# Expert stage: first layer computed transposed, from a VectorE copy of W1, with relus on ScalarE and VectorE

## The diff under test

The product of the first layer swaps its operands: the weights are now stationary and the transposed rows moving, so that the hidden tile comes out transposed in two PSUM banks, 128 hidden units by 128 rows each. The two transposes of the hidden tile and the first VectorE bias go. The bias of the first layer, now one value per partition, is stored as two further columns of W1 (258 columns for each expert) and is applied with the relu. VectorE copies the expert's 258 columns into one of four places, three tiles ahead of their use. ScalarE does the relu of the first half for all tiles and of the second half for odd tiles; VectorE does the second half for even tiles. The lags become 0, 2 and 4. Several waits that were left out in the steady steps are now made in every step. One load of `b1` rows for each expert goes away.

```diff
-    LAST_LAG_A, LAST_LAG_B, LAST_LAG_C = 7, 6, 17
+    LAST_LAG_A, LAST_LAG_B, LAST_LAG_C = 7, 4, 17
-        hb = [cb(EH) for _ in range(2)]
+        w1t = [cb(WS) for _ in range(4)]
...
+            def hidden(b, p, q, done):
+                A.activation(hT[p][:, q * P:(q + 1) * P], PS[:, 2 + 2 * q + p, 0:P], ACT.Relu,
+                             bias=w1t[b % 4][:, EH + q:EH + q + 1]).then_inc(s[done], 1)
             def step_b(t):                                        # ScalarE
-                if (b := t.at(4)) is not None:
-                    p = t.par(4)
+                if (b := t.at(2)) is not None:
+                    p = t.par(2)
                     act.wait_ge(s["hT_mm"], b + 1)
-                    wait_edge(act, t, s["y_mm"], b - 1)
-                    A.activation(hT[p], PS[:, 4 + p, 0:EH], ACT.Relu).then_inc(s["hT_cp"], 1)
+                    wait_free(act, s["y_mm"], b - 1)
+                    hidden(b, p, 0, "hT0_made")
+                    if p == 1:
+                        hidden(b, p, 1, "hT1_odd")
                 if (b := t.at(0)) is not None:
                     act.wait_ge(s["xsT_mm"], b + 1)
-                    wait_edge(act, t, s["h_mm"], b - 1)
+                    wait_free(act, s["hT_mm"], b - 1)
                     cp(xsT[t.par(0)], PS[:, t.par(0), 0:D], "xsT_cp")
...
+            def weight(t, lag):                                   # VectorE
+                b = t.at(lag)
+                e = experts.of(t, lag)
+                wait_free(dve, s["hT_mm"], b - 3)
+                wait_free(dve, s["hT0_made"], b - 3)
+                wait_free(dve, s["hT1_odd" if b % 2 else "hT1_even"], (b - 4) // 2 + 1)
+                V.tensor_copy(w1t[b % 4], W1s[:, bass.ds(e, 1), :].rearrange("q o h -> q (o h)")).then_inc(s["w1t_made"], 1)
...
-                    V.tensor_tensor(hb[p], PS[:, 2 + p, 0:EH],
-                                    b1s[:, bass.ds(e, 1), :].rearrange("q o h -> q (o h)"), ALU.add).then_inc(s["h_made"], 1)
+                if (b := t.at(2)) is not None and t.par(2) == 0:
+                    dve.wait_ge(s["hT_mm"], b + 1)
+                    wait_free(dve, s["y_mm"], b - 1)
+                    dve.wait_ge(s["w1t_made"], b + 1)
+                    V.tensor_scalar(hT[0][:, P:2 * P], PS[:, 4, 0:P], w1t[b % 4][:, EH + 1:EH + 2], 0.0,
+                                    ALU.add, ALU.max).then_inc(s["hT1_even"], 1)
+                if (b := t.at(-1)) is not None:
+                    weight(t, -1)
...
             def step_b(t):                                        # TensorE
-                    pe.wait_ge(s["hT_cp"], b + 1)
+                    pe.wait_ge(s["hT0_made"], b + 1)
+                    pe.wait_ge(s["hT1_odd" if p else "hT1_even"], b // 2 + 1)
...
-                    for q in range(2):
-                        last = T.transpose(PS[:, 4 + p, q * P:(q + 1) * P], hb[p][:, q * P:(q + 1) * P], ident[:, :])
-                    last.then_inc(s["hT_mm"], 1)
...
-                    mm(PS[:, 2 + p, 0:EH], xsT[p], W1s[:, bass.ds(e, 1), :].rearrange("q o h -> q (o h)")).then_inc(s["h_mm"], 1)
+                    pe.wait_ge(s["w1t_made"], b + 1)
+                    wait_free(pe, s["hT0_made"], b - 1)
+                    wait_free(pe, s["hT1_odd" if p else "hT1_even"], b // 2)
+                    for q in range(HQ):
+                        last = mm(PS[:, 2 + 2 * q + p, 0:P], w1t[b % 4][:, q * P:(q + 1) * P], xsT[p])
+                    last.then_inc(s["hT_mm"], 1)
```

More of the change, by code:

```diff
@@ L95, in flamingo_two_layers @@
     H1, DH1 = 16, D // 16
-    NE, EH = a["b1"].shape
+    NE, EH, _ = a["W2"].shape
+    HQ = EH // P
+    WS = EH + HQ
     EPS = 1e-5
@@ L138, in flamingo_two_layers @@
         XN = sb("moe_in", [P, NB, D])
-        W1s = sb("w1", [P, NE, EH])
+        W1s = sb("w1", [P, NE, WS])
         W2s = sb("w2", [P, NE, 2, D])
-        b1s = sb("b1_rows", [P, NE, EH])
         b2s = sb("b2_rows", [P, NE, D])
@@ L294, in flamingo_two_layers @@
             ro pick ro_e ro_cnt ro_et ro_done ro_exp idx_made scat_made0 scat_made1
-            xs_loaded0 xs_loaded1 xsT_mm xsT_cp h_mm h_made hT_mm hT_cp y_mm y_made ys_stored0 ys_stored1
+            xs_loaded0 xs_loaded1 xsT_mm xsT_cp w1t_made hT_mm hT0_made hT1_even hT1_odd y_mm y_made ys_stored0 ys_stored1
             gy_made0 gy_made1 ctxc_loaded c_consts u_made x2_made x2b_made stats3 agg3 varc_made rsc_made xn3_made xT3_mm xT3_cp
@@ L307, in flamingo_two_layers @@
         out_rows = out.rearrange("b n d -> (b n) d")
-        w1_rows = a["W1"].rearrange("e d h -> (e d) h")
         w2_rows = a["W2"].rearrange("e h d -> (e h) d")
@@ L411, in _ @@
                         sp.dma_start(W1s[:, bass.ds(e, 1), :].rearrange("p o h -> p (o h)"),
-                                     w1_rows[bass.ds(e * D, D), :]).then_inc(s["moe_loaded"], 16)
+                                     a["W1b"][:, bass.ds(e, 1), :].rearrange("p o h -> p (o h)")).then_inc(s["moe_loaded"], 16)
                         sp.dma_start(W2s[:, bass.ds(e, 1), :, :].rearrange("p o c d -> p (o c) d"),
@@ L415, in _ @@
                     else:
-                        sp.dma_start(b1s[:, bass.ds(e, 1), :].rearrange("p o h -> p (o h)"),
-                                     a["b1"][bass.ds(e, 1), :].to_broadcast([P, EH])).then_inc(s["moe_loaded"], 16)
                         sp.dma_start(b2s[:, bass.ds(e, 1), :].rearrange("p o h -> p (o h)"),
@@ L1060, in _ @@
             assert chain["kq_step"] == SETUP_STEPS
-            dve.wait_ge(s["moe_loaded"], 4 * 16 * NE)
+            dve.wait_ge(s["moe_loaded"], 3 * 16 * NE)
             dve.wait_ge(s["ro_done"], NCH)
             experts = Experts(dve, ETI)
+            def weight(t, lag):
[5 more added lines that the diff above has]
+                V.tensor_copy(w1t[b % 4], W1s[:, bass.ds(e, 1), :].rearrange("q o h -> q (o h)")).then_inc(s["w1t_made"], 1)
             def step_b(t):
-                if (b := t.at(6)) is not None:
-                    p = t.par(6)
-                    e = experts.of(t, 6)
+                if (b := t.at(4)) is not None:
+                    p = t.par(4)
+                    e = experts.of(t, 4)
                     dve.wait_ge(s["y_mm"], b + 1)
-                    k = t.ring(6, 2 * GT)
+                    k = t.ring(4, 2 * GT)
                     if k % GT == 0:
@@ L1079, in step_b @@
                                     b2s[:, bass.ds(e, 1), :].rearrange("q o h -> q (o h)"), ALU.add).then_inc(s["y_made"], 1)
[L1080 to L1084, removed]
-                    V.tensor_tensor(hb[p], PS[:, 2 + p, 0:EH],
-                                    b1s[:, bass.ds(e, 1), :].rearrange("q o h -> q (o h)"), ALU.add).then_inc(s["h_made"], 1)
+                if (b := t.at(2)) is not None and t.par(2) == 0:
[6 more added lines that the diff above has]
+                    weight(t, -1)
+            weight(Step(0, 0, NCH * NT), 0)
             run_steps(dve, NCH * NT, 0, NCH * NT + LAST_LAG_B, True, step_b, LOOPB, LAST_LAG_B + 2)
@@ L1313, in _ @@
             pe.wait_ge(s["kq_step"], 2)
-            pe.wait_ge(s["moe_loaded"], 4 * 16 * NE)
+            pe.wait_ge(s["moe_loaded"], 3 * 16 * NE)
             for last in ("OT0_cp", "KA_cp", "xT1_cp", "V0_cp", "x1_made", "xT2_cp", "lg_made"):
@@ L1330, in step_b @@
                     last.then_inc(s["y_mm"], 1)
[L1331 to L1334, removed]
-                    for q in range(2):
-                        last = T.transpose(PS[:, 4 + p, q * P:(q + 1) * P], hb[p][:, q * P:(q + 1) * P], ident[:, :])
-                    last.then_inc(s["hT_mm"], 1)
                 if (b := t.at(2)) is not None:
                     p = t.par(2)
-                    e = experts.of(t, 2)
                     pe.wait_ge(s["xsT_cp"], b + 1)
-                    wait_edge(pe, t, s["h_made"], b - 1)
-                    mm(PS[:, 2 + p, 0:EH], xsT[p], W1s[:, bass.ds(e, 1), :].rearrange("q o h -> q (o h)")).then_inc(s["h_mm"], 1)
+                    pe.wait_ge(s["w1t_made"], b + 1)
[4 more added lines that the diff above has]
+                    last.then_inc(s["hT_mm"], 1)
                 if (b := t.at(0)) is not None:
@@ L1469 @@
                                    np.zeros_like(data["ctxT"][:, :, :full - nk])], axis=2)
+    w1, b1 = data.pop("W1"), data.pop("b1")
+    ne, _, eh = w1.shape
+    data["W1b"] = np.concatenate([w1.transpose(1, 0, 2), b1.reshape(ne, eh // 128, 128).transpose(2, 0, 1)], axis=2)
     nc = bacc.Bacc("TRN2", target_bir_lowering=False, num_devices=1)
```

## What the kernel has to compute

```python
# D_MODEL, EXPERT_DIM, NUM_EXPERTS, TOP_K = (128, 256, 16, 2)
logits = jnp.einsum('sbd,de->sbe', x, Wg) + bg + bias
vals, idx = jax.lax.top_k(logits, TOP_K)
w = jax.nn.softmax(vals - jnp.max(vals, axis=-1, keepdims=True), axis=-1)
cw = jnp.einsum('sbk,sbke->sbe', w, jax.nn.one_hot(idx, NUM_EXPERTS, dtype=x.dtype))
h = jax.nn.relu(jnp.einsum('sbd,edh->esbh', x, W1) + b1[:, None, None, :])
y = jnp.einsum('esbh,ehd->esbd', h, W2) + b2[:, None, None, :]
out = jnp.einsum('esbd,sbe->sbd', y, cw)
```

## The kernel as it stood

| what | value |
|---|---|
| time, median of 3 runs | 1096.23 us (1096.14 to 1099.98) |
| profiled execution: time, span | 1096.04 us, 1094.3 us |
| TensorE busy, whole span | 990.5 us (91%) |
| VectorE, ScalarE, GpSimd busy, whole span | 76%, 54%, 58% |
| 520 to 540 us (inside stage B): TensorE | 20.00 of 20 us busy, 151 matmul records, granted clock 1.00 |
| 520 to 540 us: VectorE, ScalarE, GpSimd | 11.10, 11.06, 15.11 of 20 us busy |
| 480 to 500 us: granted clock | 0.92 |
| 460 to 480 us (end of routing): TensorE busy, granted clock | 6.00 of 20 us, 0.50 |
| VectorE, bias of the first layer (L1085, 128x256) | mean 424 ns, x160 |
| VectorE, bias of the second layer (L1078, 128x128) | mean 289 ns, x160 |
| TensorE records of the second layer and first layer | first at 483.9 us, last at 671.7 us |
| First gather of results (L611) | 583.4 us |

### Its profile

One profiled execution on the slowest core, in us unless ns is written; L12 is line 12 of the kernel. 1 busy time (PEld: TensorE's weight loads), 2 busy tenths in 40 slices (PEclk: granted clock), 3 DMA queues, 4 the chain that ended last, 5 costly groups with the idle time before them and its releaser, 6 DMA issues. The chain is left out here.

```text
span 1094.3 us, 40252 instructions
## 1 busy us (share of the span) xinstructions
PE 990.5 (91%) x13496; PEld 830.1 (76%) x13498; DVE 833.5 (76%) x2572; ACT 593.8 (54%) x1415; POOL 634.0 (58%) x1059
## 2 busy tenths in 40 slices
PE   4999999995999999569999997899999999899993
PEld 3778787784878777359999996778888787788872
DVE  1777777777777777565555555789999999999984
ACT  1666666663666666225555553345555555555564
POOL 2333333331677777756653556568777777677646
PEclk9999999997999999769999998899999999999996
DMA  3411122331333420025544554111111111111101
GB/s 77 96 41 41 41 50 53 82 77 36 89 96 101 106 77 22 30 89 158 158 142 132 144 148 110 34 40 35 37 37 34 37 34 39 32 37 35 35 21 33
DMA packets 106903, 74.40 MB, mean 68 GB/s; under 512 B 21360, under 2 KB 98288, under 8 KB 106736
## 3 DMA queue, kind: packets, MB, share of 16 engines
q1 hardware_dynamic: 98544, 55.40, 19.5%
q0 software_dynamic: 8192, 16.79, 5.5%
HBM read 38.60 MB, written 33.55 MB: 66 GB/s over the span
## 5 line engine op out<-in xcount | busy, mean ns | idle before, releaser
L688 ACT ACTIVATE arena<-PS 77x512 f32<-77x512 f32 (+4 forms) x736 | 308.2, 442 | 387.8 <-PE PS L1204 263.8
L1204 PE MATMUL PS<-arena 128*32 128x128 f32 (+5 forms) x9488 | 428.6, 289 | 45.7 <-DVE arena L1173 21.1
L1204 PEld LDWEIGHTS PS<-arena 128*32 128x32 f32 (+4 forms) x9488 | 344.3, 145 | 110.8 <-DVE arena L1173 31.3
L611 POOL DMA_INDIRECT moe_in<-moe_results,slot x128 | 129.1, 1009 | 138.2 <-PE PS L1204 73.5
L1204 PE MATMUL PS<-w,arena 128*128 x960 | 187.3, 313 | 0.4 <-ACT arena L688 0.4
L539 POOL TENSOR_TENSOR arena<-arena,minus_half 128x2 f32<-128x2 f32 (+1 forms) x70 | 47.7, 681 | 182.4 <-DVE arena L862 163.9
L1204 PEld LDWEIGHTS PS<-w,arena 128*128 128x128 f32 x960 | 133.8, 193 | 13.4 <-issue 1.5
L1085 DVE TENSOR_TENSOR arena<-PS,b_rows 128x256 f32<-128x256 f32 x160 | 67.7, 424 | 82.6 <-PE PS L1204 78.7
L1204 PEld LDWEIGHTS PS<-arena,wk_wq 128*128 128x128 f32 x512 | 79.8, 196 | 44.8 <-issue 42.2
L1097 DVE TENSOR_REDUCE arena<-PS 128x8 f32<-128x616 f32 x128 | 96.3, 794 | 10.6 <-PE PS L1204 9.9
L1204 PE MATMUL PS<-wo,arena 128*128 128x128 f32 x640 | 99.7, 287 | 1.5 <-ACT arena L688 0.9
(11 more groups left out here) (149 smaller groups left out, 1697.3 us busy)
## 6 DMA issues: line engine op xcount, KB each, us to landing
moe_rows<-zeros SPq DMA_DIRECT2D x64, 160.0 KB, 2.5
arena<-moe_rows SPq DMA_DIRECT2D x40, 256.0 KB
moe_results<-arena SPq DMA_DIRECT2D x40, 256.0 KB
residual<-in_x SPq DMA_DIRECT2D x64, 64.0 KB
w<-in_W SPq DMA_DIRECT2D x32, 128.0 KB
arena<-in_ctxC SPq DMA_DIRECT2D x64, 64.0 KB
out<-arena SPq DMA_DIRECT2D x64, 64.0 KB, 1.6
arena<-in_ctxT SPq DMA_DIRECT2D x32, 77.0 KB, 2.0
```

The source lines that it names most:

```text
L611: g.indirect_dma_start(out=gathered(b, k), out_offset=None, in_=ys_flat[b // CB][:, :], in_offset=bass.IndirectOffsetOnAxis(ap=POS[k][:, b ...
L688: A.activation(o, i, ACT.Copy).then_inc(s[done], 1)
L1204: return T.matmul(o, l, r, start=start, stop=stop)
```

## On the chip

The edit hardly moved the run time (-0.4%).

The changed kernel takes 1092.97 us (27 runs, 1089.77 to 1099.33) against 1097.77 us before in the same sessions (27 runs). The ratio is 0.996, 95% interval 0.9948 to 0.9972: faster by 0.4%, and 24 us more than the 1069 us forecast. The profiled execution took 1093.11 us, its span is 1091.0 us.

What follows compares the result with a forecast made beforehand. The prediction took TensorE to set stage B's pace, at a 1.0 us step. 1096 us less 32 us for 160 shorter steps, plus 5 us for chunk 1's scatters, gave about 1069 us, 8 in 10 between 1058 and 1086 us.

Steps and rivals of the forecast that it cites:

- TensorE sets the pace at 1.21 us, and its records need 0.97 to 1.01 us after the change: Stage B: TensorE busy without a gap; after the change row transpose 0.11, first layer 0.45, second layer 0.45 us.
- ScalarE gets tight, 0.65 us for even and 1.02 us for odd tiles: Stage B, ScalarE: from 278 ns a copy and 372 ns one with bias, a mean of 0.84 us a tile.
- I expect a step of 1.0 us: Stage B: each step 0.2 us shorter than before, times 160 tiles, 32 us saved.
- The rival in the prediction, that ScalarE's chain becomes the step: Stage B: idle gaps of 0.55 us remain, mean step 1.39 us, giving 1125 us; slower by over 0.5% had chance 0.08.
- The scatters of chunk 1 cost 5 us: Stage B, chunk 1's start: rows ready near 565 to 569 us, TensorE wanting them near 562; 5 us of the saving lost.
- Stage C moves up unchanged: Stage C, after the expert stage: it starts earlier and adds no term to the forecast.

## Looking back

### Why the prediction was wrong

The forecast was 1069 us; the change gave 1092.97 us against 1097.77 us, a ratio of 0.996 (0.9948 to 0.9972). **The main cause is the step of the expert stage: 1.15 us where 1.00 us was forecast, over 151 steps some 23 us of TensorE's time.** Behind it stood a second error that the slow step hid: GpSimd's scatters of chunk 1 were in the forecast with 5 us, and once the step was short, leaving half of them out was worth 13.3 us. That is why the step brought nearly to its forecast (1.03 us, with the expert of W2 fixed when the program is built) gave 1083.47 us, only 9.5 us less than the changed kernel.

The step comes from one chain. The first layer of an odd tile ends, ScalarE does two relus one after the other (0.62 us), and only then does TensorE's register arithmetic for the address of W2 run: in the trace it stands behind the wait for the hidden tile. One such chain runs from 541.30 us, the first record of the first layer, to the first weight load of the second layer at 543.05 us: 1.75 us, of which the last 0.43 us, behind the end of the wait, hold three register instructions. In a short step these weights load as the transpose ahead of them starts, here at 542.75 us, so the chain had 1.45 us. The 0.30 us too much are the 0.30 us by which this step is longer than 1.00 us.

What shows it: with the expert of W2 fixed, so that both the table read and the arithmetic are gone, the step was 1.03 us and the kernel took 1083.47 us; with the read kept and the arithmetic alone gone, 1.045 us and 1084.32 us. With the arithmetic kept and the second relu of odd tiles left out the step was 1.05 us. Either shortening of the chain brings back most of the step; both at once (1.03 us) add little. The waits that are now made in every step were all kept where the arithmetic was gone, so they are not the cause by themselves; the arithmetic without the new waits was not run. And the arithmetic costs time only where the chain is short of it: the kernel before has more of it on TensorE (629 register instructions from 500 to 660 us, 516 in the changed kernel) and hides it at an even 1.21 us a step. The read of the table word alone costs little where it stands. In the changed kernel it adds to the longest step of four, 1.34 us: there TensorE's instruction stream, already late from the odd tile before, reaches the read late.

The Trainium skill, in "Perfetto Trace Analysis", Per-engine timelines, states that an instruction that only the sequencer handles waits in the sequencer, which takes the next one after it is done, while a matmul goes into a wait queue and leaves the sequencer free. The trace agrees with the first half: the wait for the relus is a record of the sequencer, 0.54 us long, and the first register instruction starts 0.06 us behind its end; no row here shows the second half. The place of the wait is not what costs, though: with the expert fixed, the wait for an odd tile's second relu is a record of the sequencer as well (0.68 us, to 540.36 us), the weights load 0.13 us behind it, and TensorE is not idle.

Point by point:

- *TensorE sets the pace at 1.21 us, and its records need 0.97 to 1.01 us after the change.* Right. The short steps of the changed kernel take 1.00 us, and with the arithmetic gone nearly all steps do.
- *ScalarE gets tight, 0.65 us for even and 1.02 us for odd tiles.* About right as busy time: 0.37 us for one relu and 0.62 us for two, and 0.27 us for the copy, so 0.64 and 0.89 us.
- *I expect a step of 1.0 us.* This is the step that failed. It was taken from sums of busy time: no engine had more than some 1.0 us of work in a step, and the chain through two engines was not timed against the two steps that it has. The rival in the prediction, that ScalarE's chain becomes the step, looked in the right place, odd tiles, but priced ScalarE's idle gaps, 1.39 us a step, not the part on TensorE.
- *The scatters of chunk 1 cost 5 us.* The mechanism was right, its size was not. The forecast left the last scatter at 562.4 us, as in the kernel before, and had TensorE go on at 565 to 569 us. The last one started at 568.5 us in the changed kernel, at 565.8 us with the expert fixed and at 569.3 us with one relu for odd tiles as well, and TensorE went on at 574.1, 571.0 and 574.5 us; why the scatters ended later stays open. At the step of the changed kernel TensorE waits only 1.14 us for them, as it comes late itself. At a step of 1.03 us it waits 10 to 11 us and starts again at a granted clock of 0.50. With half of the scatters left out, on top of a fixed expert and one relu, the kernel took 1071.32 us against 1084.60 us, 13.3 us less. So with the step as forecast the kernel would have ended at 1081 to 1084 us and not at 1069, by an estimate: 1083.47 us less 0.03 us for each of the 80 steps behind the wait, or the 1084.60 us as measured.
- *Stage C moves up unchanged.* Nearly: 417.0 us before, 418.2 us after. Two small losses were not foreseen. TensorE stands 3.9 us at the start of the stage for VectorE's first copy of weights, which makes the filling of the pipeline 2.2 us longer, and the stage itself began 1.5 us later in the profiled execution; what made that so was not tried (in the kernels of the experiments it began between 474.5 and 476.7 us). With the expert fixed, stage C itself took 419 to 421 us; that was not tried either.

### What to carry to other kernels

When a change takes work off the engine that sets the pace, time the longest chain between its buffers against the new, shorter step, from the end of one product over the other engine's instructions to the first record of the next; sums of busy time do not hold it. Look in the sequencer's records for what stands between the wait for the data and the product: register arithmetic for an address there is part of the chain. To do it ahead of that wait is the next thing to try, and was not tried here; a table read moved to where TensorE had no lead made the kernel slower, 1104.24 us. Then look for what runs at a pace of its own beside the stage: here 64 scatters on GpSimd that were just in time at 1.21 us a step are some 10 us late at 1.03.

### What the runs showed of the hardware

- Register arithmetic behind a wait on TensorE: from the end of the sequencer's wait to the weight load, three instructions for one address took 0.34 us in the median (0.43 us in the step at 542.75 us), two took 0.24 us, for the tiles that TensorE of the changed kernel stood idle for.
- The read of a table word into a TensorE register is a record of 0.30 us in the changed kernel (median). Moved behind the second layer's records and ahead of the first layer's, it was one of 0.57 us and left TensorE idle for 0.47 and 0.63 us in two steps, and the kernel took 1104.24 us. The Trainium skill gives about 600 ns as the floor of a `tensor_load`, in "DMA: Bandwidth & Descriptors", Latency and other measured facts. The records of 0.30 us here lie below it, and the measurement decides.
- Where TensorE stood 11.4 us for the rows of chunk 1, the two steps behind it took 1.97 and 1.92 us instead of 1.00, at a granted clock of 0.50, which was back at 1.00 from 580 us: such a wait costs more than its length.
